# Sparse attention in a four-layer kernel: two heads' row entropies as diagonals of matrix products, thresholds straight from the exponential, projection in halves

### What does this kernel compute?

```
attn = jnp.einsum('bhnd,bhmd->bhnm', q, k) * scale           # 8 heads, n = 256
prob = jax.nn.softmax(attn, axis=-1)
entropy = -(prob * jnp.log(jnp.clip(prob, 1e-12))).sum(-1).mean(-1)
hid = jax.nn.relu(entropy[..., None] @ g1_w.T + g1_b)
ratio = jax.nn.sigmoid(hid @ g2_w.T + g2_b)[..., 0] * 0.9 + 0.1
keep = jnp.clip(jnp.ceil(ratio * n).astype(jnp.int32), 1, n)
srt = jnp.flip(jnp.sort(attn, axis=-1), axis=-1)
kth = jnp.take_along_axis(srt, keep - 1, axis=-1)            # indices cut short here
sparse = jnp.where(attn >= kth, attn, -jnp.inf)
p = jax.nn.softmax(sparse, axis=-1)
out = jnp.einsum('bhnm,bhmd->bhnd', p, v)                    # then the projection
```

### What does the change do?

- Two of VectorE's four heads get their row entropies in another way: ScalarE writes relu(rZ * attn - rZ * floor), TensorE multiplies it with the unnormalised probabilities, contracting over the rows, and VectorE sums the diagonal of that 128x128 product.
- The order of VectorE's work moves with it: the maxima of one more head come behind the entropies. `FILL` and the `keep_warm` counts on TensorE are smaller.
- The exponential of the gate is compared with constants directly, in place of computing the number to keep and comparing that with the ranks.
- The group statistics over pairs of channels come from one product with 128 columns in place of two products.
- The attention output is scaled and projected in two halves of 128 columns, from two PSUM banks.

```diff
...
+TRACED = 2
...
-FILL = ((5, 5, 5, 5, 0, 1, 1), (2, 2, 2, 2, 2, 2, 2), (2, 2, 2, 2, 2, 2, 1))
+FILL = ((5, 5, 4, 2, 0, 0, 0), (2, 2, 2, 2, 2, 2, 2), (2, 2, 2, 2, 2, 2, 1))
...
+def limit_of(rank):
+
+    past = (rank - 1) - 0.1 * L
+    return 0.9 * L / past if past > 0 else HIGHEST
+
+
...
-        BY_POOL, BY_DVE = slice(0, POOL_HEADS // 2), slice(POOL_HEADS // 2, HEADS // 2)
+        BY_POOL, BY_DVE = slice(0, POOL_HEADS // 2), slice((POOL_HEADS + TRACED) // 2, HEADS // 2)
+        BY_TRACE = slice(POOL_HEADS // 2, (POOL_HEADS + TRACED) // 2)
+        TRACE_BANK = (1, 2)
+        traced = ORDER[POOL_HEADS:POOL_HEADS + TRACED]
...
-            pe.wait_ge(const["gn_eps"], 3)
+            pe.wait_ge(const["gn_eps"], 4)
...
-            pe.matmul(psum[0:64, at, 0:2], averages, gn_mv_1[:], start=True, stop=True)
-            pe.matmul(psum[0:64, at, 2:3], W["pair_diff"], gn_mv[:, 0:1], start=True, stop=True).then_inc(GN["pair"], 1)
+            pe.matmul(psum[:, at, 0:2], averages, gn_mv_1[:], start=True, stop=True).then_inc(GN["pair"], 1)
...
+        def trace_pe(pe, k):
+
+            for n, t in enumerate(tiles_of(traced[k])):
+                pe.wait_ge(AT["lifted"], QT * k + n + 1)
+                for c in range(QT):
+                    ins = pe.matmul(psum[:, TRACE_BANK[k], 0:P], prob[:, t, P * c:P * c + P], kept[:, t, P * c:P * c + P],
+                                    start=(n == 0 and c == 0), stop=(n == QT - 1 and c == QT - 1))
+            ins.then_inc(AT["traced"], 1)
+
...
-            keep_warm(pe, WARM_BANK, 6)
+            keep_warm(pe, WARM_BANK, 4)
...
-            keep_warm(pe, WARM_BANK, 3)
+            keep_warm(pe, WARM_BANK, 1)
...
-                    ins = pe.matmul(psum[at:at + STRIP, PV_BANK, P * g:P * g + P], values[:, 2 * c + g, STRIP * r:STRIP * r + STRIP],
-                                    keptT[k % TURNS][:, c, P * t:P * t + P], start=(k == 0), stop=(k == HEADS - 1),
+                    ins = pe.matmul(psum[at:at + STRIP, PV_BANK[g], 0:P], values[:, 2 * c + g, STRIP * r:STRIP * r + STRIP],
+                                    keptT[k % TURNS][:, c, P * t:P * t + P], start=(k < 2), stop=(k >= HEADS - 2),
...
-            for _ in range(7):
+            for _ in range(8):
...
-            pe.wait_ge(AT["best"], TILES * 3 + QT)
-            for k in range(POOL_HEADS):
-                if k == POOL_HEADS - 1:
-                    keep_warm(pe, WARM_BANK, 4)
+            pe.wait_ge(AT["best"], TILES * 3 + QT * 3)
+            for k in range(POOL_HEADS - 1):
...
-            keep_warm(pe, WARM_BANK, 4)
+            keep_warm(pe, WARM_BANK, 2)
+            trace_pe(pe, 0)
+            entropy_pe(pe, POOL_HEADS - 1)
+            trace_pe(pe, 1)
+            keep_warm(pe, WARM_BANK, 2)
...
-            for step in range(2):
-                pe.wait_ge(AT["gate_dve"], step + 1)
-                keep_warm(pe, WARM_BANK, 4)
-            for step in range(1 + AHEAD):
+            pe.wait_ge(AT["gate_dve"], 1)
+            keep_warm(pe, WARM_BANK, 5)
+            for step in range(AHEAD):
...
-            for k in range(2, HEADS, 2):
+            for k in range(2, HEADS - 2, 2):
...
-                if k + 2 < HEADS:
-                    values_pe(pe, k)
+                values_pe(pe, k)
+            turn_pe(pe, HEADS - 2)
+            turn_pe(pe, HEADS - 1)
+            values_pe(pe, HEADS - 3)
...
-                    for c in range(QT):
-                        at = STRIP * (QT * t + c)
-                        ins = pe.matmul(psum[at:at + STRIP, SHARE_BANK, P * g:P * g + P],
-                                        row_share[:, t, STRIP * g:STRIP * g + STRIP], W["ident"], start=True, stop=True)
+                    ins = pe.matmul(psum[64 * t:64 * t + 64, SHARE_BANK, P * g:P * g + P], row_share[:, t, g, :], W["ident"],
+                                    start=True, stop=True)
...
-            pe.wait_ge(AT["oT"], 1)
...
+                pe.wait_ge(AT["oT"], g + 1)
...
+            act.wait_ge(AT["floor"], 3)
+            for h in traced:
+                for t in tiles_of(h):
+                    act.activation(kept[:, t, :], attn[:, t, :], ACT.Relu, bias=lift[:, t:t + 1],
+                                   scale=rZ[:, t:t + 1]).then_inc(AT["lifted"], 1)
...
-            act.wait_ge(AT["gate_dve"], 2)
-            act.activation(above_top[:], keep[:], ACT.Relu, bias=over_col[:], scale=OVER_SCALE, accum_out=over[:]).then_inc(AT["gate_act"], 1)
+            act.wait_ge(AT["gate_act"], 1)
+            act.activation(above_top[:], gexp[:], ACT.Relu, bias=over_col[:], scale=-1.0, accum_out=over[:]).then_inc(AT["gate_act"], 1)
...
-            n, at = GN, psum[0:64, GN_BANK[s], 0:3]
+            n, at, away = GN, psum[0:64, GN_BANK[s], 0:2], psum[64:P, GN_BANK[s], 0:1]
...
-            dve.tensor_scalar(gn_var[:], at[:, 2:3], at[:, 2:3], at[:, 1:2], ALU.mult, ALU.add).then_inc(n["var"], 1)
+            dve.tensor_scalar(gn_var[:], away, away, at[:, 1:2], ALU.mult, ALU.add).then_inc(n["var"], 1)
...
+        def lifts_dve(dve):
+
+            dve.wait_ge(AT["floor"], 2)
+            dve.scalar_tensor_tensor(pairs_of(lift[:], BY_TRACE), pairs_of(floor[:], BY_TRACE), -1.0, pairs_of(rZ[:], BY_TRACE),
+                                     ALU.mult, ALU.mult).then_inc(AT["floor"], 1)
+            for h in traced:
+                dve.memset(mlz[:, QT * h + 1:QT * h + 2], -2 * LOG_CLIP)
+
+        def traces_dve(dve):
+
+            for k, h in enumerate(traced):
+                dve.wait_ge(AT["traced"], k + 1)
+                ins = dve.scalar_tensor_tensor(line[:, P * k:P * k + P], psum[:, TRACE_BANK[k], 0:P], -1.0, W["ident"], ALU.mult, ALU.mult,
+                                               accum_out=mlz[:, QT * h:QT * h + 1])
+            ins.then_inc(AT["ent_rows"], 1)
+
...
-            dve.tensor_tensor(logs, logs, mine, ALU.subtract).then_inc(AT["ent_rows"], 1)
+            dve.tensor_tensor(logs, logs, mine, ALU.subtract)
...
-        def gate_dve(dve):
+        def keep_dve(dve):
+
+            dve.tensor_scalar(above_top[:], gexp[:], 1.0, None, ALU.add)
+            dve.drain()
+            dve.reciprocal(keep[:], above_top[:])
+            dve.drain()
+            dve.tensor_scalar(keep[:], keep[:], 0.9 * L, 0.1 * L, ALU.mult, ALU.add)
+            dve.drain()
+
+        def thresholds_dve(dve):
...
-            dve.tensor_scalar(gexp[:], gexp[:], 1.0, None, ALU.add)
-            dve.drain()
-            dve.reciprocal(gden[:], gexp[:])
-            dve.drain()
-            dve.tensor_scalar(keep[:], gden[:], 0.9 * L, 0.1 * L, ALU.mult, ALU.add).then_inc(AT["gate_dve"], 1)
-            dve.drain()
-
-        def thresholds_dve(dve):
-
-            dve.scalar_tensor_tensor(beyond[:], W["ranks"][:, FIRST_RANK - 1:TOP].unsqueeze(1).to_broadcast([P, TILES, NEAR]), -1.0,
-                                     keep[:].unsqueeze(2).to_broadcast([P, TILES, NEAR]), ALU.add, ALU.is_ge)
+            dve.scalar_tensor_tensor(beyond[:], gexp[:].unsqueeze(2).to_broadcast([P, TILES, NEAR]), 1.0,
+                                     limits[:].unsqueeze(1).to_broadcast([P, TILES, NEAR]), ALU.add, ALU.is_ge)
...
-            dve.scalar_tensor_tensor(flag_i[:], psum[:, ENT_BANK, TIES], float(L * L), over[:], ALU.mult, ALU.add)
+            dve.tensor_scalar(flag_i[:], psum[:, ENT_BANK, TIES], over[:], 0.0, ALU.add, ALU.is_gt)
...
-            dve.drain()
+            keep_dve(dve)
...
-            count = best_dve(dve, [(3, k) for k in range(PEELED)], count)
+            count = best_dve(dve, [(3, k) for k in range(PEELED - 1)], count)
...
-            dve.wait_ge(AT["floor"], 2)
-            entropy_dve(dve, ORDER[half:])
+            lifts_dve(dve)
+            entropy_dve(dve, ORDER[POOL_HEADS + TRACED:])
...
-
-            best_dve(dve, [(3, HEADS - 1)], count)
+            traces_dve(dve)
+
+            best_dve(dve, [(3, PEELED - 1), (3, HEADS - 1)], count)
...
-            gate_dve(dve)
...
-            dve.tensor_copy(row_share[:].rearrange("p t (h d) -> p t h d", h=HEADS),
-                            rZ2[:].rearrange("p (h t) -> p t h", t=QT).unsqueeze(3).to_broadcast([P, QT, HEADS, HD])).then_inc(AT["row_share"], 1)
-            dve.wait_ge(AT["pv"], HEADS)
+            for c in range(QT):
+                ins = dve.tensor_copy(row_share[:, :, :, STRIP * c:STRIP * c + STRIP].rearrange("p t g (r d) -> p t g r d", d=HD),
+                                      rZ2[:].rearrange("p (g r t) -> p t g r", g=2, t=QT).unsqueeze(4).to_broadcast([P, QT, 2, HEADS // 2, HD]))
+            ins.then_inc(AT["row_share"], 1)
...
-            dve.tensor_tensor(oT[:], bank(PV_BANK), share[:], ALU.mult).then_inc(AT["oT"], 1)
+            for g in range(2):
+                dve.wait_ge(AT["pv"], HEADS - 1 + g)
+                dve.tensor_tensor(oT[:, P * g:P * g + P], bank(PV_BANK[g], P, P), share[:, P * g:P * g + P], ALU.mult).then_inc(AT["oT"], 1)
...
```

(38 more changed lines are left out.)

### Where does the old version spend its time?

One profiled execution on the slowest core, in us unless ns is written; L12 is line 12 of the kernel. 1 busy time (PEld: TensorE's weight loads), 2 busy tenths in 40 slices (PEclk: granted clock), 3 DMA queues, 4 the chain that ended last, 5 costly groups with the idle time before them and its releaser, 6 DMA issues.

```text
span 131.7 us, 1993 instructions; the slowest of 8 cores (130.2 to 131.7 us)
## 1 busy us (share of the span) xinstructions
PE 114.1 (87%) x631; PEld 64.7 (49%) x631; DVE 96.5 (73%) x258; ACT 81.1 (62%) x184; POOL 54.9 (42%) x98
## 2 busy tenths in 40 slices
PE   7599997999888979999888599999978989897820
PEld 2225884668333567543343134546735765674410
DVE  1412799999464668997999989389643599999771
ACT  3037899999589119995999902155620879894000
POOL 5288407999810511768769940000001000673010
PEclk9968999999999999999999959999999999999997
DMA  2999400000000000000000000000000000000000
GB/s 54 224 310 263 110 0 0 5 2 2 2 0 0 0 0 0 5 0 0 0 0 0 0 5 2 0 0 2 7 0 0 0 0 0 5 0 0 0 0 20
DMA packets 843, 3.36 MB, mean 26 GB/s; under 512 B 128, under 2 KB 256, under 8 KB 704
## 3 DMA queue, kind: packets, MB, share of 16 engines
q1 hardware_dynamic: 832, 3.23, 9.5%
HBM read 3.16 MB, written 0.07 MB: 25 GB/s over the span
## 4 chain that ended last, share of the span: by engine, by line
PE 39%; DVE 24%; ACT 18%; issue 11%; DMA 2%; POOL 1%; POOLq 0%; DVEq 0%; ACTq 0%
DVE state_all L1115 12%; PE psum L458 11%; PE psum L676 5%; ACT above L974 4%; DVE psum L1132 4%; ACT prob L960 3%; PE psum L664 3%; PE psum L722 3%; ACT decay L896 3%; DMA table_first<-in_first 2%; PE psum L686 2%; PE psum L694 2%; DVE read_all L1120 2%; ACT L873 2%; PE psum L654 2%
## 5 line engine op out<-in xcount | busy, mean ns | idle before, releaser
L458 PE MATMUL psum<-zeros 128*128 128x512 bf16 x92 | 24.5, 401 | 0.0
L313 POOL TENSOR_TENSOR gn_rs<-gn_var,neg_half 64x1 f32<-64x1 f32 x4 | 2.2, 553 | 37.9 <-DVE gn_var L1081 37.9
L1198 DVE MAX8 top<-psum 128x8 f32<-128x256 f32 x44 | 15.6, 416 | 1.5 <-PE psum L686 1.3
L540 PE MATMUL psum<-read_all,table_mid 128*128 128x256 f32 x56 | 14.2, 390 | 1.0 <-DVE read_all L1120 1.0
L896 ACT ACTIVATE decay<-minus_dt,rate 128x255 f32<-128x255 f32 x32 | 13.8, 499 | 1.3 <-DVE minus_dt L1109 1.2
L458 PEld LDWEIGHTS psum<-zeros 128*128 128x128 bf16 x92 | 8.2, 103 | 11.7 <-issue 5.0
L676 PE MATMUL psum<-zeros 128*128 128x512 bf16 x49 | 13.9, 380 | 0.0
L974 ACT ACTIVATE above<-attn,neg_top 128x256 bf16<-128x256 f32 x30 | 13.3, 511 | 0.0
L540 PEld LDWEIGHTS psum<-read_all,table_mid 128*128 128x128 f32 x56 | 9.9, 190 | 3.7 <-DVE read_all L1120 1.8
L1115 DVE TENSOR_TENSOR_SCAN state_all<-decay,state_all 128x512 f32<-128x512 f32 (+1 forms) x6 | 10.1, 1683 | 0.4 <-ACT decay L896 0.4
L686 PE MATMUL psum<-above,push 128*128 128x256 bf16 x30 | 7.2, 281 | 2.7 <-ACT above L974 2.1
(11 more groups left out here) (273 smaller groups left out, 247.0 us busy)
## 6 DMA issues: line engine op xcount, KB each, us to landing
table_late<-in_late SPq DMA_DIRECT2D x1, 1200.0 KB, 11.6
table_mid<-in_mid SPq DMA_DIRECT2D x1, 749.5 KB, 7.3
table_early<-in_early SPq DMA_DIRECT2D x1, 401.0 KB, 4.8
rows<-in_rows SPq DMA_DIRECT2D x1, 352.0 KB, 12.3
rows<-in_rows SPq DMA_DIRECT2D x1, 208.0 KB, 12.3
table_first<-in_first SPq DMA_DIRECT2D x1, 128.5 KB, 3.2
out<-out_sb SPq DMA_DIRECT2D x1, 64.0 KB, 2.0
rows<-in_rows SPq DMA_DIRECT2D x1, 48.0 KB, 12.2
```

Of the source, the lines that this page charges most:

```text
L458: pe.matmul(bank(k, P, 512), zeros[:, 0:P], zeros[:], start=True, stop=True)
L540: ins = pe.matmul(bank(MAMBA_BANK["y"]), W["ident"], read[g][:, j, :], start=False, stop=(g == NCH - 1 and j == PER - LAST - 1))
L1198: dve.max(top[:, t, taken], source).then_inc(AT["best"], 1)
```

### How long did it take before?

| what | value |
|---|---|
| time, median of 3 runs | 134.3 us (134.04 to 134.46) |
| the profiled execution's own time | 133.47 us |
| its span on the slowest core | 131.7 us |
| busy TensorE / VectorE / ScalarE / GpSimd | 114.1 / 96.5 / 81.1 / 54.9 us |
| products on zeros, lines 458 and 676 | 24.5 us (x92) and 13.9 us (x49) |
| chain of waits, by engine | TensorE 39%, VectorE 24%, ScalarE 18% |
| attention output `oT` on the chain (line 1391) | 0.44 us |
| granted TensorE clock, core mean | 0.969 (slowest core), 0.989 to 0.991 (the others) |
| granted clock, 74 to 78 us and 78 to 82 us | 0.71 and 0.87 |

### What was expected?

TensorE and ScalarE were taken to alternate on the path, with TensorE bounding the stretch from the last push to the log-row sum. 1.2 - 0.4 + 0.85 + 0.6 + 0.2 = 2.45 us gave 131.9 us, range 130.8 to 133.6.

### What happened to the run time?

Change in run time: -2.9%.

The kernel is faster: the ratio to the kernel before is 0.9708 (95% interval 0.9667 to 0.9749), which is 3.9 us of 134.17 us. The three compared executions took 130.15 to 130.26 us, under the low end of the range. The comparison leaves out executions in which one die lagged: of the changed kernel these are three of six, at 133.38 to 133.84 us, so that the median of its four timed executions is 131.9 us, and the profiled execution is one of them.

A forecast was written before the change was run, and what follows sets the result against it.

The forecast's parts named there:

- Six fillers fewer in the first ranking round: First ranking round, ahead of the last v product: six of 22 fillers go, 1.3 us; counted as 1.2 us earlier.
- The entropy stretch: Last push to log-row sum product, TensorE the path: six fillers go (1.7 us), eight FP32 products come; grows 0.4 us.
- by somewhat less: First ranking round: VectorE follows ScalarE's gain of 1.2 us by somewhat less; no size given.
- VectorE's relief: Entropy stretch: VectorE loses four of eight entropy tiles, done in TensorE's shadow, so that brings nothing by itself.
- The gate: Between the gate's exponential and comparison: three small VectorE operations go, 0.85 us, all on the path.
- One statistics product less: Group normalisations: one product less each, 0.20 us, at three places surely on the path: 0.6 us.
- The projection in halves: Attention output: the projection starts on its first half, gaining 0.2 us of the 0.44, an estimate.
- The way to the other side: Eight new products and gate: TensorE's clock stays lower with twelve fillers fewer, 3.7 us more, 135.6 us; slower: 0.08.

### Why was the prediction wrong, and where it was right?

**The main cause, and the step that failed.** The change gained 3.9 us (134.17 to 130.25 us by the ratio). The prediction added up gains and losses between the attention layer's first ranking round and its projection and the statistics products, 2.45 us in all, and put the start of the kernel at nothing, though the change sends an eighth product on ones through TensorE there. The larger part of the gain comes from that start. With the eighth product alone taken out of the changed kernel again it took 132.87 us, 2.7 us more, while its quick cores (the group with the shortest spans) stayed at 128.1 us.

What happens there: in the profiled execution of the kernel before, with seven products, six of eight cores had TensorE at 1.2 GHz, 0.43 us for 512 columns, until about 11.7 us, and ScalarE's first operation of the scan began at 13.3 to 13.9 us; as changed it began at 11.3 to 11.8 us on seven cores. By their spans half of the cores of the kernel before (68 of 136 in the compared executions) were late by some 2 us in this way; among eight cores there was one every time. The slowest core spanned 131.8 us where a quick one spans 129.1. The changed kernel had no late core in 24, and its slowest core spanned 128.4 us for 128.1. That is 2.7 us down to 0.3 us, so 2.4 us, and 1.0 us comes from a quick core's shorter path; together 3.4 us, which is what the executions at 133.58 and 130.17 us differ by. The remaining half microsecond is between two sets of executions of the kernel before. The 24 cores are those of three compared executions; over all six, 7 of 48 cores were late, against 102 of 152 before.

**The eighth product is needed but does not do it alone.** Put alone into the kernel before it gained nothing that the measurement can tell (ratio 0.9965, 0.9912 to 1.0019), though late starts fell to 5 of 32. With the merged statistics product as well they were 6 of 72 and the gain still nothing (0.9969, 0.9918 to 1.002), as 20 of 72 cores now fell to a lower clock later, one profiled core to 0.50 between 50 and 56 us, which cost it 3.6 us. One profiled core of the changed kernel fell in the same place and took 132.0 us. Which other part of the change makes such cores rarer, if any does, was not isolated; the eighth product together with the six fillers fewer was not run.

**Late starts have a second cause.** VectorE's first normalisation, an operation of 0.40 us, took 1.70 to 1.94 us on five profiled cores beside GpSimd's casts, and TensorE waited for it. With eight products four of the five cores with a slow start are of this kind.

**Six fillers fewer in the first ranking round: 1.2 us forecast, 1.26 us measured.** ScalarE's wait for v fell from 1.58 to 0.32 us. Those fillers alone, taken out of the kernel before, gave the same 26.98 us from the copy of k to the last log, and 1.1 us at the end of a quick core, which is all that a quick core gained from the whole change. Right in mechanism and size.

**The entropy stretch: growth by 0.4 us forecast, 1.5 us measured.** The count of products and fillers was right (the two diagonals took 1.20 and 1.16 us for the 1.02 us each of the forecast). What was missed is what VectorE meets when it is earlier. Two maxima had moved behind the row entropies, and VectorE was to follow ScalarE's gain "by somewhat less". Counted from the scan's first operation, VectorE's floors (the clip limits of the rows) now start 2.15 us earlier, and GpSimd's last multiplication only 0.79 us earlier, so that the two run side by side. An operation of 0.17 us took 1.17 us and ended with GpSimd's, and the diagonals wait for it. With that multiplication held back until the floors were written, the floors took 0.17 us again and quick cores ended 1.0 us earlier. This is the second step that failed, a wait that the sum did not have. The Trainium skill, "SBUF — State Buffer", section "Who interferes with whom", says that VectorE and GpSimd share a pair of ports which the first to start keeps for its whole instruction, where VectorE's operation is of a kind that takes it, or has two SBUF inputs and GpSimd reads SBUF. The traces agree: a `tensor_scalar` stretched to 1.17 us and a `tensor_tensor` of two SBUF tiles to 0.82 us, each ending within 0.04 us of GpSimd's operation, and one entropy tile to 1.49 us, ending 0.29 us after it.

**VectorE's relief brings nothing by itself: right.** Without the diagonals a quick core ended 1.0 us earlier (127.1 us for 128.1). But the kernel's time was 2.2 us higher, 132.34 us, as 8 of 24 cores were late. On a single core the diagonals cost, on eight cores they paid in these runs; that they do so by keeping TensorE occupied is argued and not shown.

**The gate: 0.85 us forecast, 0.80 us measured** between the exponential and the first mask. Right. Two neighbouring stretches, in which fillers were dropped too, gave another 0.15 and 0.29 us that were not in the sum; the fillers' share of that was not tested by itself.

**One statistics product less: 3 x 0.20 us forecast, about 3 x 0.1 us.** The merged product takes 0.35 us for 0.25 + 0.20 us: the term was priced as if the second product fell away and the first stayed as it was. Quick cores of the kernel before with eight products spanned 129.0 us with it and 129.3 us without. **The projection in halves: 0.2 us forecast, 0.05 us measured** (1.11 us for 1.16 us), since the two halves take 0.30 us and a further 0.14 us pass before the product starts; the stretch ahead grew by 0.10 us.

**The sum.** Of 2.45 us forecast for the path, a quick core shows 1.0 us: 1.1 us went to the longer entropy stretch and 0.45 us to the two overpriced terms, while 0.4 us came unasked around the gate, and the rest is spread over small entries. The missed start then brought 2.4 us, so that the time ended below the range. The two errors have opposite signs; that the outcome lies near the forecast of 131.9 us is luck.

**The way to the other side** was a lower clock in the entropy stretch. It is real, and the kernel before shows it too (0.71 between 74 and 78 us on its slowest core). In the changed kernel core 0 had a granted clock of 0.55 between 73 and 76 us and ended 0.5 us after a core at 1.00; with GpSimd's multiplication held back it had 0.54 there and ended 1.3 us after. The forecast price was 3.7 us, and the loss strikes single cores. What was left out is that the kernel before was already paying such a price at its start.

The Trainium skill, "TensorE: Matmul & The Clock Gate", section "What's actually happening", says that the moment at which the clock rises hangs on a phase that does not begin anew with the kernel, so that it differs from run to run. The runs agree that it is not fixed by the program: with seven products in the changed kernel two cores of one execution had 0.81 us and 1.44 us for the same three fillers.

### What carries over to other kernels?

On eight cores the time is a maximum. Look at the spans of all cores, and split a change's gain into what a quick core wins and how often a core is late; the second was the larger here, and one edit can cure a late start without moving the time, since another late core takes its place. Price the products at the start of a kernel by their own durations, and ask of every small VectorE operation that moves in time which GpSimd operation it will run beside. In the collisions here the operation that started second took the wait (1.17 us for 0.17 us, 1.94 us for 0.40 us), and twice it was the one on the path.

### What did the hardware show that was not expected?

- The granted clock of the profile is 1.00 for stretches at the start in which every product of 512 columns takes 0.42 to 0.46 us, twice its later price. The durations show the level; the column does not.
- With seven products at the start 14 of 24 profiled cores had the later fillers of the start at the lower level, wholly or in part, up to about 11.7 us; with one product of 0.43 us more it was 5 of 40.
- An operation on 128x8 values took 0.97 to 1.18 us in place of 0.17 us beside a GpSimd multiplication, on all eight cores; one on 64x256 values took 1.94 us in place of 0.40 us beside GpSimd's casts, on few cores, while on others the same two overlapped and it took 0.41 us.
- The number of cores that lose their clock in a later stretch differs between kernels that are alike there: over all executions 11 of 80 in the kernel before with eight products and 24 of 80 with the merged statistics product as well. These are counts over few executions, and the cause was not found.
